# The second attention of a two-layer kernel: twenty places for exponentials and value products in two groups

## The chip, the cores and the metric

The kernel runs on one core of a Trainium2 chip. The metric is the device time of one execution in microseconds. The kernel before took 1574.3 us (median of three runs, 1573.12 to 1575.83).

## The reference

Two batches of 1024 tokens of width 256 pass through four blocks, each followed by a residual sum and a layer norm: a differential attention, a gated feed-forward layer with a Walsh-Hadamard transform, a second attention, and a mixture of experts. Only the second attention matters here:

```python
q = split_heads(x @ Wq + bq)          # 16 heads of 16
k = split_heads(x @ Wk + bk)
v = split_heads(x @ Wv + bv)
attn = jnp.einsum('bhqd,bhkd->bhqk', q, k) / jnp.sqrt(jnp.float32(HEAD_DIM))
attn = attn + alibi                   # a slope per head times the key's place
attn = jnp.where(causal, attn, jnp.finfo(jnp.float32).min)
p = jax.nn.softmax(attn, axis=-1)
out = jnp.einsum('bhqk,bhkd->bhqd', p, v).transpose(0, 2, 1, 3).reshape(Bx, Tx, C)
return out @ Wo + bo
```

## The kernel before

The second attention works on eight pairs of heads in each batch. Scores are computed twice. First with the query rows on the partitions, in 18 pieces a0 to a17 of 512 columns: VectorE reduces each to negated row maxima (`row_max`, lines 2087 and 2091), and after piece a17 finishes them (`max_cols`, the token m0 for the first half of the rows and m1 for the second; its last instruction is line 2105). TensorE turns the maxima (`max_rows`, line 1204, tokens n0 and n1) and ScalarE copies them into rows of the query stack `QS` (line 1613). Then the scores are computed again with keys on the partitions, in 18 transposed pieces t0 to t17 (line 1224), and since the maxima are rows of the stack, ScalarE can take the exponential of each at once (`weights1`, line 1621) into a place of 512 columns in `PT`. POOL sets the future keys of the diagonal blocks to zero (`cut_future`, line 2421).

The value products (line 1246) read those places. They come in ten rounds; each round is four matmuls on four column tiles of the array of 32 columns each, all summed in bank 6. Rounds are collected in groups (`ROUNDS_V`); ahead of a group TensorE waits for the exponentials and cuts of all its pieces, and behind it `pv1_done` frees the places that no later group needs (`V_LAST`). In the last group of a pair the sums are complete, ScalarE copies them out (token c0, line 1632), TensorE turns them (o0, line 1259), and VectorE divides (lines 2115 and 2122).

The banks set what waits for what: row pieces use banks 0 to 2 in turn, so piece a(j) waits until VectorE has done a(j-3) (line 1183); transposed pieces use banks 3 to 5, so t(j) waits until ScalarE has done t(j-3) (line 1214). Bank 7 serves n0, n1 and o0 in turn. An exponential waits for the group that frees its place (line 1619).

The order of every engine is one list that is written out by hand, `slot1(p)`: each engine walks through it and does its own part of each token. In slot p the a, m and n tokens belong to pair p+1, the t and v tokens to pair p, and the w, c and o tokens (the last value group and the output) to pair p-1. Slot 0 has no w, c and o, and its first four t pieces are in another list, `FIRST1`; slot 7, for the last pair, has no a, m and n; behind it stand w, c and o alone. So slots 1 to 6 of each batch have the full order.

The transposed x, `XT_h` and `XT_l` (line 115), is read by the projections ahead of the attention's pairs and written again after the layer norm that follows the attention.

Of the kernel before, what the change touches and what calls it, by code (L numbers as in the profile page):

```python
# [24 lines left out]
F32 = mybir.dt.float32  # L25
# [4 lines left out]
ACT = mybir.ActivationFunctionType  # L30
# [3 lines left out]
P = 128  # L34
B, T, HID = 2, 1024, 256
NT = T // P
KC = HID // P
HALF = 512
# [26 lines left out]
PIECES1, TURNED1, FIRST_HALF = 18, 18, 5  # L65
RING1 = 3
PT_COLS = 12 * 512
A_FREE = 1024
ROUNDS_V = (2, 2, 3, 3)
GROUPS_V = len(ROUNDS_V)  # L70
MAX_ROW = 0
SHIFT1 = 96.0
MAX_COLS = SLOT1 + 2
SCALE1 = float(D1 ** -0.5)
# [20 lines left out]
def build(nc, d):  # L95
    with ExitStack() as ctx:
        program(nc, d, ctx)


def program(nc, d, ctx):  # L100
    def sem(name):
        return ctx.enter_context(nc.semaphore(name))

    def sb(name, shape, dt=F32, scope=ctx):
        return scope.enter_context(nc.sbuf_tensor(name, shape, dt))
# [6 lines left out]


    X = sb("X", [P, NT, ROW])
    XT_h = sb("XT_h", [P, KC, T], F32R)
    XT_l = sb("XT_l", [P, KC, T], F32R)
    ident_r = sb("ident_r", [P, P], F32R)
# [95 lines left out]
    Vs = sb("Vs", [P, NT, HEADS1, 32], F32, s)  # L213
# [28 lines left out]
    with ExitStack() as s:  # L242
        QK_h = sb("QK_h", [P, 4, T], F32R, s)
        QK_l = sb("QK_l", [P, 4, T], F32R, s)
        PT = sb("PT", [P, PT_COLS], F32, s)
# [152 lines left out]
    t_used = sem("t_used")  # L398
# [19 lines left out]
    def tile(i, n=P):  # L418
        return slice(i * n, (i + 1) * n)
# [61 lines left out]
    def bank1(i):  # L481

        return ps[i // 2][:, tile(i % 2, HALF)]

    def slot1(p):

        order = """a0 a1 a2 t0 t1 t2 a3 w3 c0 a4 t3 t4 a5 t5 a6 a7 t6 o0 a8 t7 a9 a10 t8 t9 v0 a11 m0 t10 a12  # L490
                   a13 v1 t11 t12 a14 t13 a15 t14 n0 a16 a17 t15 v2 m1 t16 t17 n1""".split()
        tokens = [(x.rstrip("0123456789"), int(x.lstrip("abcdefghijklmnopqrstuvwxyz"))) for x in order]
        late = (("w", GROUPS_V - 1), ("c", 0), ("o", 0))
        if p == 0:
            return [t for t in tokens if t not in late and (t[0] != "t" or t not in FIRST1)]
        if p == PAIRS1 - 1:
            return [t for t in tokens if t[0] not in ("a", "m", "n")]
        return list(late) if p == PAIRS1 else tokens
# [33 lines left out]
    def x_bank(k, j):  # L532

        return ps[X_BANKS[k][j // 2]][:, tile(j % 2, HALF)]
# [46 lines left out]
    for j, piece in enumerate(T_PIECES):  # L581
        at = 0
# [4 lines left out]
    def diagonals(j):  # L587

        starts = itertools.accumulate([z - a for n, kb, a, z in T_PIECES[j]], initial=0)
        return [at // P for at, (n, kb, a, z) in zip(starts, T_PIECES[j]) if a == kb * P]  # L590
# [3 lines left out]
    def v_rounds(c):  # L594


        if c in (0, 3):
            n = 0 if c == 0 else 1
            return [(0, n, 0), *((kb, 1 - n, 3) for kb in range(2)), (1, n, 0), *((kb, 1 - n, 3) for kb in range(2, NT))]
        n = c - 1  # L600
        return [*((kb, n, 1) for kb in range(4)), *((kb, 1 - n, 2) for kb in range(6))]

    def v_group(k):

        first = sum(ROUNDS_V[:k])
        return [(r, c, *v_rounds(c)[r]) for r in range(first, first + ROUNDS_V[k]) for c in range(4)]

    def v_needs(k):
        return {T_AT[n, kb, q][0] for r, c, kb, n, q in v_group(k)}

    V_LAST = [max(k for k in range(GROUPS_V) if j in v_needs(k)) for j in range(TURNED1)]
    PT_SLOTS = PT_COLS // HALF

    def pt_free(p, j):

        g = TURNED1 * p + j - PT_SLOTS
        return None if g < 0 else GROUPS_V * (g // TURNED1) + V_LAST[g % TURNED1]

    def pt_slot(p, j):
        return (TURNED1 * p + j) % PT_SLOTS * HALF  # L620

    def n_level(j):
        return max(2 * (a // HALF) + n + 1 for n, kb, a, z in T_PIECES[j])
# [19 lines left out]
    def _(sp):  # L643
# [89 lines left out]
        def store(b):  # L733
            for q in range(STORES):
                sp.wait_ge(ln_done, LN_B * b + LN_B - NT + (q + 1) * (NT // STORES))
                t = slice(q * (NT // STORES), (q + 1) * (NT // STORES))
                sp.dma_start(d["out"][b].rearrange("(t p) n -> p t n", p=P)[:, t], X[:, t, 0:HID]).then_inc(out_done, 16)

# [21 lines left out]
        for b in range(B):  # L760
# [6 lines left out]
            sp.wait_ge(out_done, 16 * STORES * b + 1)  # L767
            sp.dma_start(X[:, :, 0:HID], d["x"][b].rearrange("(t p) n -> p t n", p=P)).then_inc(xd_in, 16)
            if b == 0:
# [53 lines left out]
    def _(pe):  # L823
# [7 lines left out]
        def transpose_x(b, k, h):  # L831

            for j in (2 * h, 2 * h + 1):
# [6 lines left out]
                for c in range(KC):  # L840
                    for r in range(2):
                        mm = nc.tensor.transpose(x_bank(k, j)[:, c * 2 * P + r * P:c * 2 * P + (r + 1) * P],  # L842
                                                 (X if k else Xn)[:, 2 * j + r, tile(c)], ident[:] if b or k else ident_raw[:])
                mm.then_inc(xt_ps, 1)
# [384 lines left out]
        def attn1_pair(b, p):  # L1229
            G = PAIRS1 * b + p  # L1230

            def weigh_values(p, k):

                G = PAIRS1 * b + p
                pe.wait_ge(t_used, TURNED1 * G + max(v_needs(k)) + 1 + RING1)
                if p < PAIRS1 - 1:
                    pe.wait_ge(p_cut, len(CUT) * (G - b) + sum(j <= max(v_needs(k)) for j in CUT))
                if k == 0:
                    pe.wait_ge(ots_done, G + 1)
                if k == 0 and p == 0:  # L1240
                    pe.wait_ge(vb_done, NT * b + NT)
                for r, c, kb, n, q in v_group(k):
                    cut = P if kb == 2 * q + 1 else 0
                    j, off = T_AT[n, kb, q]
                    at = pt_slot(p, j) + off
                    mm = nc.tensor.matmul(bank1(6)[32 * c:32 * c + 32, n * 2 * P + cut:(n + 1) * 2 * P],  # L1246
                                          Vs[:, kb, 2 * p + n, :], PT[:, at + cut:at + 2 * P], start=r == 0, stop=True,
                                          skip_group_check=True, tile_position=(0, 32 * c))
                mm.then_inc(pv1_done, 1)

            def output(G):

                pe.wait_ge(ots_done, G + 2)
                if p < PAIRS1:
                    pe.wait_ge(n_done, 4 * G + 8)
                else:
                    pe.wait_ge(o1_done, G)
                for blk in range(4):
                    mm = nc.tensor.transpose(bank1(7)[:, tile(blk)], OTs[:, tile(blk)], ident[:])
                mm.then_inc(o_ps, 1)  # L1260

            for kind, n in slot1(p):
                if kind == "a":
                    score_piece(b, p + 1, n)
                elif kind == "t":
                    score_piece_t(b, p, n)
                elif kind == "n":
                    max_rows(b, p + 1, n)
                elif kind == "v":
                    weigh_values(p, n)  # L1270
                elif kind == "w":
                    weigh_values(p - 1, n)
                elif kind == "o":
                    output(G - 1)
# [84 lines left out]
    def _(act):  # L1359
# [254 lines left out]

        def weights1(b, p, n):

            free, at = pt_free(p, n), pt_slot(p, n)
            if free is not None:
                act.wait_ge(pv1_done, GROUPS_V * PAIRS1 * b + free + 1)
            act.wait_ge(t_ready, TURNED1 * (PAIRS1 * b + p) + n + 1)  # L1620
            nc.scalar.activation(PT[:, at:at + HALF], bank1(RING1 + n % RING1), ACT.Exp, scale=SCALE1).then_inc(t_used, 1)  # L1621

        def attn1_pair(b, p):
            G = PAIRS1 * b + p
# [83 lines left out]
    def _(dve):  # L1708
# [8 lines left out]
        def residual(b, k, t, y):  # L1717
            return nc.vector.tensor_tensor(X[:, t, 0:HID], y, X[:, t, 0:HID], ALU.add)

        def stats(b, k, n, order=tuple(range(NT))):  # L1720
            dve.wait_ge(z_done, LN_B * b + NT * k + n + 1)
            t = order[n]
            nc.vector.bn_stats(st[:, t, :], X[:, t, 0:HID]).then_inc(ln_st, 1)

# [7 lines left out]
        def layernorm(b, k, h):  # L1732
# [5 lines left out]
            for t in range(4 * h, 4 * h + 4):  # L1738
                nc.vector.tensor_scalar(X[:, t, 0:HID], X[:, t, 0:HID], mv[:, t, 0:1], rstd[:, t:t + 1], ALU.subtract,
                                        ALU.mult).then_inc(ln_done, 1)  # L1740
# [571 lines left out]
    def _(pool):  # L2312
# [102 lines left out]
        def cut_future(G, p, j):  # L2415

            blocks = diagonals(j)
            at = pt_slot(p, j)
            part = PT[:, at:at + HALF].rearrange("p (k c) -> p k c", c=P)[:, blocks[0]:blocks[-1] + 1:max(1, blocks[-1])]
            pool.wait_ge(t_used, TURNED1 * G + j + 1 + RING1)  # L2420
            nc.gpsimd.affine_select(part, part, pattern=[[0, len(blocks)], [1, P]], compare_op=ALU.is_ge, fill=0.0, base=0,  # L2421
                                    channel_multiplier=-1).then_inc(p_cut, 1)
# [171 lines left out]
```

## Time and profile before

| | |
|---|---|
| median of three runs | 1574.3 us |
| the profiled execution | 1573.3 us, of which span 1571.6 us |
| TensorE matmuls busy | 1494.7 us, 95% of the span |
| VectorE busy | 1048.3 us, 67% |
| ScalarE busy | 946.8 us, 60% |
| GpSimd busy | 746.5 us, 47% |
| value products (line 1246) | 1280 matmul records |
| exponentials (line 1621) | 288, 155.1 us busy |

PE is TensorE's matmul, PEld its weight load, DVE VectorE, ACT ScalarE, POOL GpSimd. The span runs from the first to the last instruction of the profiled execution; its time is a little longer. The two second attentions lie at about 501 to 646 us and 1275 to 1420 us of the span. An f32 matmul leaves two records, so the 640 value products have 1280.

### The profile page before, as it was taken

How to read it: one execution, taken by the hardware profiler on the slowest of the kernel's cores; microseconds unless marked ns; L12 is line 12 of the kernel's file. 1: busy time of each engine (PE TensorE's matmuls, PEld its weight loads, DVE VectorE, ACT ScalarE, POOL GpSimd, SP SyncE). 2: the span in 40 equal slices, each digit the busy share in tenths (PEclk: the TensorE clock that was granted, in tenths of full speed). 3: DMA queues.
4: the chain of work that ended last, by engine and by line, in shares of the span. 5: the costliest groups of instructions: out<-in, count | busy, mean ns of one | idle time of the engine just before them, and what ended most of it. 6: DMA issues, size and time to landing. Idle time of an engine off the chain costs nothing.

```text
span 1571.6 us, 30896 instructions
## 1 busy us (share of the span) xinstructions
PE 1494.7 (95%) x10366; PEld 1291.2 (82%) x10366; DVE 1048.3 (67%) x2838; ACT 946.8 (60%) x2060; POOL 746.5 (47%) x785
## 2 busy tenths in 40 slices
PE   8999999999999999898899999999999989999885
PEld 7889989898888676687888898998988866767784
DVE  6667666676636888474576776766766478866655
ACT  5767565676534677542667566666664447775352
POOL 3747646576451222461546375655766222244531
PEclk9999999999999999999999999999999999999998
DMA  4110000102211331223220200000031133313233
GB/s 138 35 68 5 15 30 1 40 4 92 63 52 32 67 59 40 98 80 128 79 84 15 81 5 16 28 13 27 5 112 52 42 61 59 51 48 115 80 114 107
DMA packets 48197, 88.03 MB, mean 56 GB/s; under 512 B 9600, under 2 KB 30480, under 8 KB 46928
## 3 DMA queue, kind: packets, MB, share of 16 engines
q1 hardware_dynamic: 43552, 75.28, 16.7%
q0 software_dynamic: 3744, 10.26, 1.8%
q8 instruction: 75, 1.23, 0.3%
q10 hardware_dynamic: 768, 0.79, 0.2%
q14 instruction: 58, 0.48, 0.1%
HBM read 60.18 MB, written 19.76 MB: 51 GB/s over the span
## 4 chain that ended last, share of the span: by engine, by line
PE 79%; DVE 11%; ACT 4%; issue 4%; POOL 1%; DMA 0%; another core or an unknown queue 0%; DVEq 0%; ACTq 0%; SPq 0%; POOLq 0%
PE ps L414 20%; PE ps L416 19%; PE ps L415 19%; PE ps L1246 5%; PE ps L1224 4%; PE ps L952 4%; PE ps L1186 4%; PE ps L878 2%; DVE E L1842 1%; ACT PT L1621 1%; DVE PT_l L1826 1%; DVE masked L2087 1%; PE ps L842 1%; DVE nmax_part L2091 1%; DVE X L1982 1%
## 5 line engine op out<-in xcount | busy, mean ns | idle before, releaser
L1459 ACT ACTIVATE E<-E,nmax 128x128 f32<-128x128 f32 (+7 forms) x256 | 198.9, 777 | 123.3 <-DVE nmax L1842 120.8
L2361 POOL TENSOR_SCALAR E<-E,mixc 128x128 f32<-128x128 f32 (+7 forms) x128 | 96.3, 752 | 230.6 <-DVE mixc L1820 230.3
L1621 ACT ACTIVATE PT<-ps 128x512 f32<-128x512 f32 x288 | 155.1, 601 | 61.1 <-PE ps L1224 60.1
L414 PE MATMUL ps<-V_h,PT_h 128*128 128x256 f32 x576 | 165.1, 287 | 4.0 <-DVE O L1831 4.0
L416 PE MATMUL ps<-V_h,PT_l 128*128 128x256 f32 x576 | 162.8, 283 | 0.0
L415 PE MATMUL ps<-V_l,PT_h 128*128 128x256 f32 x576 | 162.6, 282 | 0.0
L1842 DVE CUSTOM_DVE_ANT_1 E<-ps,causal 128x768 f32<-128x768 f32 (+3 forms) x128 | 130.6, 1020 | 33.0 <-PE ps L416 31.7
L414 PE MATMUL ps<-K_h,Q_h 128*128 128x512 f32 (+3 forms) x384 | 141.0, 367 | 1.6 <-DVE Q_l L1764 1.3
L2421 POOL TENSOR_SCALAR_AFFINE_SELECT PT<-PT 128x256 f32<-128x256 f32 (+1 forms) x140 | 50.2, 364 | 178.6 <-ACT PT L1621 177.4
L416 PE MATMUL ps<-K_h,Q_l 128*128 128x512 f32 (+3 forms) x384 | 133.3, 347 | 0.0
L415 PE MATMUL ps<-K_l,Q_h 128*128 128x512 f32 (+3 forms) x384 | 133.0, 346 | 0.0
L2087 DVE CUSTOM_DVE_ANT_0 masked<-ps,causal 128x128 bf16<-128x128 f32 (+3 forms) x256 | 110.3, 487 | 32.6 <-PE ps L1186 32.4
L1826 DVE TENSOR_TENSOR PT_l<-ps,PT_h 128x128 fp32r<-128x128 f32 (+7 forms) x128 | 96.8, 756 | 38.7 <-ACT PT_h L1439 37.9
L1186 PE MATMUL ps<-KS,QS 128*128 128x512 f32 (+3 forms) x384 | 114.4, 374 | 2.9 <-DVE nmax L2087 1.3
L414 PEld LDWEIGHTS ps<-V_h,PT_h 128*128 128x128 f32 x576 | 109.3, 190 | 6.4 <-issue 3.0
L2364 POOL TENSOR_TENSOR E<-E,E 128x384 f32<-128x384 f32 (+3 forms) x80 | 108.5, 1357 | 6.7
L415 PEld LDWEIGHTS ps<-V_l,PT_h 128*128 128x128 f32 x576 | 109.4, 190 | 1.2
L416 PEld LDWEIGHTS ps<-V_h,PT_l 128*128 128x128 f32 x576 | 109.3, 190 | 0.0
L1224 PE MATMUL ps<-QS,KS 128*128 128x512 f32 (+3 forms) x384 | 107.9, 358 | 0.4 <-ACT QS L1613 0.4
L414 PE MATMUL ps<-XT_h,Fw_h 128*128 128x512 f32 x256 | 103.0, 402 | 3.6 <-DVE rank L2197 1.9
L416 PE MATMUL ps<-XT_h,Fw_l 128*128 128x512 f32 x256 | 101.5, 396 | 0.8 <-issue 0.7
L415 PE MATMUL ps<-XT_l,Fw_h 128*128 128x512 f32 x256 | 101.2, 395 | 0.5 <-issue 0.5
(271 smaller groups left out, 4638.7 us busy)
## 6 DMA issues: line engine op xcount, KB each, us to landing
Wa_raw<-in_wa SPq DMA_DIRECT2D x8, 1024.0 KB, 4.9
Fw_raw<-in_fa SPq DMA_DIRECT2D x32, 256.0 KB, 2.6
E_raw<-in_fe SPq DMA_DIRECT2D x8, 768.0 KB, 7.7
xs<-in_xs SPq DMA_DIRECT2D x2, 2967.0 KB, 12.6
Wa_raw<-in_wo SPq DMA_DIRECT2D x8, 512.0 KB, 3.5
yg<-ys SPq DMA_DIRECT2D x8, 512.0 KB, 5.9
xg<-xs SPq DMA_DIRECT2D x6, 645.0 KB, 7.8
KS<-QK_h SPq DMA_DIRECT2D x56, 64.0 KB
```

The costliest lines, as they stand in the source:

```text
L414: nc.tensor.matmul(out, a_h, b_h, start=start, stop=False, **kw)
L415: nc.tensor.matmul(out, a_h, b_l, start=False, stop=False, **kw)
L416: return nc.tensor.matmul(out, a_l, b_h, start=False, stop=stop, **kw)
L1186: mm = nc.tensor.matmul(bank1(j % RING1)[:, at:at + z - a], QS[:, 2 * (p % Q_PAIRS) + n, tile(i)], KS[:, p % K_PAIRS, a:z], start=at == 0, ...
L1224: mm = nc.tensor.matmul(bank[:, at:at + z - a], KS[:, p % K_PAIRS, tile(kb)], QS[:, 2 * (p % Q_PAIRS) + n, a:z], start=not diagonal and k ...
L1459: nc.scalar.activation(e[:, 0:w], e[:, 0:w], ACT.Exp, scale=-1.0, bias=nmax[:, s % 4, m:m + 1], accum_out=lsum[:, s % 4, m:m + 1]).then_in ...
L1621: nc.scalar.activation(PT[:, at:at + HALF], bank1(RING1 + n % RING1), ACT.Exp, scale=SCALE1).then_inc(t_used, 1)
L1826: nc.vector.tensor_tensor(PT_l[n % 2][:, 0:w], pt_bank(n, last)[:, 0:w], PT_h[n % 2][:, 0:w].bitcast(F32), ALU.subtract).then_inc(pt_lo, 1)
L1842: nc.vector.tensor_tensor_reduce(out=negated, in0=scores, in1=added, scale=-1.0, scalar=3e38, op0=ALU.add, op1=ALU.min, accum_out=nmax[:, ...
L2087: ins = nc.vector.tensor_tensor_reduce(out=masked[:, j % RING1, cols], in0=scores, in1=causal[:, CAUSAL - (z - a):], scale=-1.0, scalar=3e ...
L2361: nc.gpsimd.tensor_scalar(e2, e2, mixc[:, n % 4:n % 4 + 1], 1.0, ALU.mult, ALU.mult).then_inc(mix_scaled, 1)
L2364: nc.gpsimd.tensor_tensor(e1, e1, e2, ALU.add).then_inc(p_ready, 1)
```

## The change

`ROUNDS_V` becomes (5, 5): the ten rounds of value products of a pair stand in two groups, and the order is written anew: v0 (rounds 0 to 4) stands between a14 and t13, and w1 (rounds 5 to 9 of the pair before) where w3 stood. The groups v0 (between t9 and a11), v1 (between a13 and t11) and v2 (between t15 and m1) of before are gone from their places. The places for exponentials become 20: the 12 of `PT` and 8 in `PT_more`, which lies over the memory of `XT_h` and `XT_l`.

```diff
-ROUNDS_V = (2, 2, 3, 3)
+ROUNDS_V = (5, 5)
...
     X = sb("X", [P, NT, ROW])
+    with ExitStack() as r:
+        PT_more = sb("PT_more", [P, 2 * KC * T], F32, r)
     XT_h = sb("XT_h", [P, KC, T], F32R)
     XT_l = sb("XT_l", [P, KC, T], F32R)
...
-        order = """a0 a1 a2 t0 t1 t2 a3 w3 c0 a4 t3 t4 a5 t5 a6 a7 t6 o0 a8 t7 a9 a10 t8 t9 v0 a11 m0 t10 a12
-                   a13 v1 t11 t12 a14 t13 a15 t14 n0 a16 a17 t15 v2 m1 t16 t17 n1""".split()
+        order = """a0 a1 a2 t0 t1 t2 a3 w1 c0 a4 t3 t4 a5 t5 a6 a7 t6 o0 a8 t7 a9 a10 t8 t9 a11 m0 t10 a12 a13 t11
+                   t12 a14 v0 t13 a15 t14 n0 a16 a17 t15 m1 t16 t17 n1""".split()
...
-    PT_SLOTS = PT_COLS // HALF
+    PT_OWN, XT_SLOTS = PT_COLS // HALF, KC * T // HALF
+    PT_SLOTS = PT_OWN + 2 * XT_SLOTS
...
-    def pt_slot(p, j):
-        return (TURNED1 * p + j) % PT_SLOTS * HALF
+    def pt_piece(p, j, a=0, z=HALF):
+
+        slot = (TURNED1 * p + j) % PT_SLOTS
+        if slot < PT_OWN:
+            return PT[:, slot * HALF + a:slot * HALF + z]
+        slot -= PT_OWN
+        return PT_more[:, slot * HALF + a:slot * HALF + z]
```

The value products, the exponentials and the cuts take their places from `pt_piece` instead of `pt_slot`; nothing else differs.

## Rows read from the trace of the kernel before

**Rows 1.** The page, part 1: busy us of each engine, share, instructions.

```profile
PE 1494.7 (95%) x10366; PEld 1291.2 (82%) x10366; DVE 1048.3 (67%) x2838; ACT 946.8 (60%) x2060; POOL 746.5 (47%) x785
```

**Rows 2.** Busy time by window, one full pair, n1 to n1.

```profile
core 0: us, PE busy (x) PEld busy (x) DVE busy (x) ACT busy (x) POOL busy (x), PEclk, DMA share, GB/s
549.80:565.66 15.86, 15.63 (x142) 11.15 (x141) 13.19 (x48) 12.21 (x23) 4.24 (x11) 1.00 0.32 55
```

**Rows 3.** All waits of ScalarE, 549.8 to 629.1 us: total, times, longest.

```profile
ACT PT L1621 <- PE ps L1224: 17.8, 30, 1.1
```

**Rows 4.** TensorE's matmuls in order of time: start, us, line, count [idle before].

```profile
549.80 0.60 PE L1204 MATMUL ps<-ident_r,nmax_cols 128*66 128x128 f32 x4
...
553.35 0.50 PE L1186 MATMUL ps<-KS,QS 128*128 128x512 f32 x1
...
557.47 1.07 PE L1246 MATMUL ps<-PT,Vs 128*32 128x256 f32 x16
558.47 0.50 PE L1186 MATMUL ps<-KS,QS 128*128 128x512 f32 x1
558.80 0.40 PE L1224 MATMUL ps<-QS,KS 128*128 128x512 f32 x1
...
559.65 0.86 PE L1246 MATMUL ps<-PT,Vs 128*32 128x256 f32 x16
560.44 0.73 PE L1224 MATMUL ps<-QS,KS 128*128 128x512 f32 x2
561.00 0.45 PE L1186 MATMUL ps<-KS,QS 128*128 128x128 f32 x2
561.29 0.39 PE L1224 MATMUL ps<-QS,KS 128*128 128x512 f32 x1
561.53 0.40 PE L1186 MATMUL ps<-KS,QS 128*128 128x256 f32 x2
...
562.02 0.60 PE L1204 MATMUL ps<-ident_r,nmax_cols 128*66 128x128 f32 x4
562.38 0.71 PE L1186 MATMUL ps<-KS,QS 128*128 128x512 f32 x2
562.93 0.45 PE L1224 MATMUL ps<-QS,KS 128*128 128x128 f32 x2
563.61 1.50 PE L1246 MATMUL ps<-PT,Vs 128*32 128x256 f32 x24 [0.23 <-POOL PT L2421]
565.04 0.79 PE L1224 MATMUL ps<-QS,KS 128*128 128x128 f32 x4
565.66 0.60 PE L1204 MATMUL ps<-ident_r,nmax_cols 128*66 128x128 f32 x4
```

**Rows 5.** VectorE in order of time, the same pair.

```profile
550.83 0.29 DVE L2087 CUSTOM_DVE_ANT_0 masked<-ps,causal 128x128 bf16<-128x128 f32 x1 [1.77 <-PE ps L1186]
...
553.99 0.69 DVE L2087 CUSTOM_DVE_ANT_0 masked<-ps,causal 128x512 bf16<-128x512 f32 x1 [0.40 <-PE ps L1186]
...
554.63 1.89 DVE L2091 TENSOR_REDUCE nmax_part<-ps 128x1 f32<-128x512 f32 x3
...
557.13 2.57 DVE L2091 TENSOR_REDUCE nmax_part<-ps 128x1 f32<-128x512 f32 x4
...
561.60 0.29 DVE L2087 CUSTOM_DVE_ANT_0 masked<-ps,causal 128x128 bf16<-128x128 f32 x1 [0.34 <-PE ps L1186]
...
563.00 0.69 DVE L2087 CUSTOM_DVE_ANT_0 masked<-ps,causal 128x512 bf16<-128x512 f32 x1
...
564.75 0.17 DVE L2105 SCALAR_TENSOR_TENSOR nmax_cols<-nmax,nmax_cols 128x8 fp32r<-128x8 f32 x1
```

**Rows 6.** TensorE's weight loads in order of time, at a10.

```profile
556.57 0.19 PEld L1186 LDWEIGHTS ps<-KS,QS 128*128 128x128 f32 x1 [0.34 <-DVE nmax_part L2091]
```

**Rows 7.** All engines in order of time, a batch's first n1.

```profile
518.39 0.17 DVE L2105 SCALAR_TENSOR_TENSOR nmax_cols<-nmax,nmax_cols 128x8 fp32r<-128x8 f32 x1
...
518.61 0.63 PE L1204 MATMUL ps<-ident_r,nmax_cols 128*66 128x128 f32 x4 [0.63 <-DVE nmax_cols L2105]
...
519.68 0.29 DVE L2087 CUSTOM_DVE_ANT_0 masked<-ps,causal 128x128 bf16<-128x128 f32 x1 [1.12 <-PE ps L1186]
```

More of the change, by code:

```diff
@@ L1244, in weigh_values @@
                     j, off = T_AT[n, kb, q]
-                    at = pt_slot(p, j) + off
                     mm = nc.tensor.matmul(bank1(6)[32 * c:32 * c + 32, n * 2 * P + cut:(n + 1) * 2 * P],
-                                          Vs[:, kb, 2 * p + n, :], PT[:, at + cut:at + 2 * P], start=r == 0, stop=True,
+                                          Vs[:, kb, 2 * p + n, :], pt_piece(p, j, off + cut, off + 2 * P), start=r == 0, stop=True,
                                           skip_group_check=True, tile_position=(0, 32 * c))
@@ L1615, in weights1 @@
         def weights1(b, p, n):
-            free, at = pt_free(p, n), pt_slot(p, n)
+            free = pt_free(p, n)
             if free is not None:
@@ L1620, in weights1 @@
             act.wait_ge(t_ready, TURNED1 * (PAIRS1 * b + p) + n + 1)
-            nc.scalar.activation(PT[:, at:at + HALF], bank1(RING1 + n % RING1), ACT.Exp, scale=SCALE1).then_inc(t_used, 1)
+            nc.scalar.activation(pt_piece(p, n), bank1(RING1 + n % RING1), ACT.Exp, scale=SCALE1).then_inc(t_used, 1)
         def attn1_pair(b, p):
@@ L2417, in cut_future @@
             blocks = diagonals(j)
-            at = pt_slot(p, j)
-            part = PT[:, at:at + HALF].rearrange("p (k c) -> p k c", c=P)[:, blocks[0]:blocks[-1] + 1:max(1, blocks[-1])]
+            part = pt_piece(p, j).rearrange("p (k c) -> p k c", c=P)[:, blocks[0]:blocks[-1] + 1:max(1, blocks[-1])]
             pool.wait_ge(t_used, TURNED1 * G + j + 1 + RING1)
```

## The prediction

> **What bounds the kernel now.** I read the page first: TensorE is busy for 95% of the span, VectorE for 67%, ScalarE for 60% [rows 1]. The change lies in the second attention only, so the stage has to be read by itself. There the order repeats, and the 12 pairs with a full order (slots 1 to 6 of each batch) all take 15.86 us from one n1 to the next (549.80 to 565.66 in the pair shown) [rows 4]. In such a pair TensorE is busy for 15.63 of 15.86 us, VectorE for 13.19, ScalarE for 12.21 [rows 2]. The reader is to see two things: TensorE has almost no visible slack, and VectorE, which reduces each score piece from a ring of three banks, has only 2.67 us. Who shortens TensorE's work by more than 2.67 us meets VectorE even if VectorE is never starved.
>
> The waits of the same stretch come next. In five pairs ScalarE's exponentials waited 30 times, always for transposed scores and never for a value group that frees a place [rows 3]. So 12 places are enough for the order of before, and 8 more save no time by themselves; they only allow value products to come later.
>
> The third view is TensorE's order of time over one pair [rows 4], with the same for VectorE [rows 5]. From here on 0 is the first transpose of n1, at 549.80.
>
> **What a value group costs.** A round is two passes (an f32 matmul leaves two records). v0 (two rounds, four passes of 256 columns) holds the engine from 557.47 to 558.47, 1.00 us; v2 (six passes) from 563.61 to 565.04, 1.43 us; so a pass is 0.215 us and a group has 0.14 us beside its passes [rows 4]. v1, with two passes of 128 columns among four, takes 0.79, so a short pass is 0.11. Ahead of v1, t10, a12 and a13 take 0.85 us where their columns need about 0.76 (0.24, 0.23, 0.29): 0.09 at entry. Behind a group the first matmul takes 0.33 instead of 0.23 us (558.47 to 558.80): 0.10. A group thus costs 0.33 us that its products don't need. Two groups fewer are 0.66 us a pair.
>
> The Trainium skill, page "TensorEngine Tiling (Array Packing)", section Key Properties, says that a change of tiling mode drains TensorE. The trace agrees, with the 0.33 us above; by this rule alone, 32 groups fewer would be 10.6 us less, and that is the first rival below.
>
> A group of five rounds has eight long passes and two short ones: 8 x 0.215 + 2 x 0.11 + 0.14 = 2.08 us. Of the 15.86 us, 0.30 are a wait ahead of v2 (563.61, where t15 at 562.93 with its 0.29 and the entry end at 563.31) and 0.17 one at a10 [rows 4, 6]; the new pair would need 15.86 - 0.47 - 0.66 = 14.73 us if TensorE never waited.
>
> **The change, walked through one pair.** It does wait, because a score piece needs a bank that VectorE has read three pieces earlier, and VectorE has to be fed during the long groups.
>
> 1. *w1 in place of w3.* Four long passes more before a4: 0.86 us. a4's matmul moves from 3.55 (553.35) to 4.41, and VectorE reads it 0.64 later (553.35 to 553.99), at 5.05 [rows 4, 5]. Nothing else is behind: t0 to t2 and a3 are issued before, and a0 to a3 are done on VectorE well ahead of it, which idles about 1.3 us. ScalarE's copy c0 waits for the same group; it has t0 to t2 to do meanwhile.
> 2. *VectorE from a4 to a10.* Unbroken in the trace: a8 starts 3.14 us after a4 (553.99 to 557.13), then about 0.61 us a piece. So a8 starts at 8.19, a9 at 8.80, a10 at 9.41; a13 ends 7.27 after a4 (561.60 less its 0.34 of idle), at 12.32, and a14 near 13.0 [rows 5].
> 3. *v0 is gone between t9 and a11.* TensorE would be at a11 at 8.44 (the old v0's 7.67, less its entry, 0.86 later). But a11 needs a8's bank: a10 was issued 0.73 us after the start of a7's reduction (555.84, two pieces of 0.605 after 554.63) [rows 5, 6]. So a11 comes at 8.92, a12 at 9.53, a13 at 10.14. The old v0 and v1 filled just this time.
> 4. *To the new v0.* a13 after a wait 0.39, t11 and t12 0.46, a14 0.29, entry 0.09: v0 starts at 11.37 and t13 at 13.45 [rows 4].
> 5. *VectorE starves.* t13 takes 0.33 behind a group, a15 is issued at 13.78 and reaches VectorE about 0.54 later (its halves end 0.40 after its start, 561.53, and a4 was read 0.14 after its matmul's end), at 14.32: 1.3 us idle after a14. From t13 to n0 is 0.73 us (561.29 to 562.02) and 0.10 more behind a group, then 0.36 to a16: 14.64 [rows 4]. VectorE starts on a16 0.64 later, at 15.28, and from there to the end of m1 is 1.92 (563.00 to 564.92) [rows 5]: 17.20.
> 6. *n1 waits.* It needs m1. TensorE has left a16, a17 (0.55), t15 (0.29), t16 and t17 (0.52), and v2 is no longer among them, so it stands at n1 at 16.00 and waits 1.2 us; behind it in the queue are n1 and all of the next pair's scores. The first n1 of a batch shows this wait as it is: L2105 ends at 518.56, n1 starts at 518.61, and VectorE has its next piece at 519.68, 1.12 us after it stopped [rows 7].
> 7. The next a0 is read at 17.20 + 1.12 = 18.32; in the old pair it is read at 1.03 (550.83). The period is 17.29 us: VectorE's 13.19 plus some 4.1 us in which it has nothing to read.
>
> So +1.43 us a pair, 12 times: +17.2 us. POOL's cuts and the exponentials are no new condition: v0 now needs pieces 0 to 6 and stands behind t12, w1 needs what w3 needed. The 8 new places add no instruction; their memory is the transposed x's, which TensorE reads for the last time ahead of t0 and which is written again after the attention, so this costs nothing.
>
> Two stretches are bounded only. Slot 0 has no w and no output, so VectorE is ahead there: from -0.66 (two groups less) to +0.57 (the steady difference less 0.86). The last pair has no reductions; its last group follows the last exponential, +0.86 for four more passes at most, and -0.66 at best. I take 0 for both, as gain and cost lie equally near; for two batches together they can shift the sum from -2.6 to +2.9 us.
>
> The profiled execution took 1573.3 us (span 1571.6), 1.0 below the median 1574.3. Sum: 1573.3 + 17.2 = 1590.5, and 1591.5 as a median, which I name.
>
> The Trainium skill, page "Perfetto Trace Analysis", section Optimization Strategy, advises interleaving work when the most-contended engine changes over time. The trace agrees so far as v0, v1 and v2 now stand where VectorE lags; the size comes from the walk.
>
> **Rivals.**
> *A, TensorE is the bound (faster).* If VectorE keeps up, each pair takes 14.73 us: 12 x -1.13 = -13.6, with up to 0.66 for each of the four other pairs: 1558 to 1561. For it: 15.63 of 15.86 us busy. Against it: VectorE would have to idle less than 14.73 - 13.19 = 1.54 us a pair, and two blocks of 2.08 us, each behind a ring of at most three pieces, and the turn m1, n1, a0 take more than that. It turns faster than now from 2.67 us of idle down. The Trainium skill, page "Perfetto Trace Analysis", section Identifying the Most-Contended Engine, says to optimise that engine first, which would be TensorE here and gives this time.
> *B, n1's wait is hidden (no change).* If VectorE reaches m1's end before 16.0, the waits at a11 to a13 remain and the period is 16.0: +1.7 us, 1576. For it: in the old pair m1 ends at 15.12, 0.7 ahead of n1. Against it: step 5, where a15 can't be read before v0 is over.
> *C, ScalarE is late as well (slower still).* c0 now waits for w1, 0.86 us longer, and the next pair's t3 to t5 are read behind it on ScalarE; if their three banks fill up, TensorE waits for them, up to another 0.86 a pair, 10.3 in all: 1602. Against it: ScalarE has 15.86 - 12.21 = 3.65 us of slack in the old pair [rows 2].
>
> **Chances.** The forecast 0.77, with a range of its own of 1584 to 1597: 0.25 us a pair either way in steps 2 to 6 (3 us), and the bounds of the two other stretches. A 0.09, B 0.06, C 0.08. A change under 0.2% (3 us) is about what a measurement of this kernel can tell from none. Faster 0.10, within 0.2% 0.06, slower 0.84. The range 1578 to 1600 leaves out A and B below and most of C above.
>
> **What would show it.** In the profile after: n1 to n1 in a full pair 17.3 us; each pair's value products in two blocks of 2.1 us; TensorE at L1204 released by VectorE's L2105 about 1.2 us late in each pair; waits at L1186 for reductions just behind t9; VectorE busy 13.2 us of the pair and idle about 4; no exponential waiting for a value group. I am wrong if VectorE's idle time before its masked reductions does not grow by more than 1 us a pair, or if n1 never waits.

## The result and the profile after

The changed kernel takes 1590.48 us (median of 8 runs, 1587.47 to 1594.47) beside 1574.1 us of the kernel before (8 runs): a ratio of 1.0106, 95% interval 1.009 to 1.0122. It is slower by about 1.1%. The forecast was 1591.5 us, with a range of 1584 to 1597. The profiled execution after took 1588.5 us, of which span 1586.7.

The engines' work is the same as before [rows 1]; only the span is longer. Part 1 of the page of the changed kernel:

```profile
PE 1495.3 (94%) x10366; PEld 1290.3 (81%) x10366; DVE 1049.4 (66%) x2838; ACT 948.2 (60%) x2060; POOL 745.2 (47%) x785
```

The full pair has grown from 15.86 us [rows 2] to 17.44 in the pair shown (17.41 to 17.44 over the 12). The window of one full pair, n1 to n1, with the columns of rows 2:

```profile
552.58:570.02 17.44, 15.72 (x140) 11.07 (x141) 13.29 (x48) 12.44 (x24) 4.23 (x12) 1.00 0.29 50
```

VectorE's work is 13.19 us in the old pair and 13.29 in the new; what has grown is the rest of the pair, from 2.67 to 4.15 us. TensorE's busy time, 15.72 us, tells nothing of this: 90% still looks full.

The line numbers move up by six to eight: L1186 is now L1194 (score pieces), L1204 L1212 (n0, n1), L1224 L1232 (transposed pieces), L1246 L1253 (value products), L1621 L1628 (exponentials), L2421 L2427 (POOL's cuts), L2087 and L2091 L2094 and L2098 (reductions), L2105 L2112 (end of m1). The waits of TensorE and of VectorE in the five pairs from 552.58 to 639.7 us (total, times, longest):

```profile
PE ps L1212 <- DVE nmax_cols L2112: 6.5, 5, 1.3
PE ps L1194 <- DVE nmax_part L2098: 1.6, 5, 0.3
```

```profile
DVE masked L2094 <- PE ps L1194: 19.2, 15, 1.4
```

The same wait of VectorE in five pairs of the kernel before, 549.8 to 629.1 us:

```profile
DVE masked L2087 <- PE ps L1186: 12.1, 15, 1.8
```

n1 now waits for m1 once in each pair, 1.3 us every time; in the old pair it never did. VectorE idles 19.2 us in five pairs, three times in each: those are the three places of the walk. That is 3.84 of the 4.15 us; the rest lies in gaps too short for this view. The wait has grown by 1.42 us a pair; the prediction called itself wrong if it did not grow by more than 1 us.

Part of TensorE's waiting doesn't show as idle time, because a matmul's record still runs while the next weight load waits. The waits of the weight loads of score pieces for reductions, five pairs after, then five before:

```profile
PEld ps L1194 <- DVE nmax_part L2098: 9.0, 20, 0.8
```

```profile
PEld ps L1186 <- DVE nmax_part L2091: 3.8, 10, 0.4
```

That is one reason why TensorE's busy time stays where it was, although two groups a pair are gone.

TensorE's and VectorE's rows of the new pair, in order of time, show VectorE's three gaps and the wait at n1 one by one; 0 is n1 at 552.58:

```profile
552.58 0.60 PE L1212 MATMUL ps<-ident_r,nmax_cols 128*66 128x128 f32 x4 [1.30 <-DVE nmax_cols L2112]
...
557.00 0.50 PE L1194 MATMUL ps<-KS,QS 128*128 128x512 f32 x1
...
561.52 0.50 PE L1194 MATMUL ps<-KS,QS 128*128 128x512 f32 x1 [0.31 <-DVE nmax_part L2098]
...
563.95 0.64 PE L1253 MATMUL ps<-PT_more,Vs 128*32 128x256 f32 x8
...
566.03 0.50 PE L1232 MATMUL ps<-QS,KS 128*128 128x512 f32 x1
...
567.19 0.71 PE L1194 MATMUL ps<-KS,QS 128*128 128x512 f32 x2
...
570.02 0.60 PE L1212 MATMUL ps<-ident_r,nmax_cols 128*66 128x128 f32 x4 [1.31 <-DVE nmax_cols L2112]
```

```profile
557.64 0.69 DVE L2094 CUSTOM_DVE_ANT_0 masked<-ps,causal 128x512 bf16<-128x512 f32 x1 [1.25 <-PE ps L1194]
...
560.78 2.47 DVE L2098 TENSOR_REDUCE nmax_part<-ps 128x1 f32<-128x512 f32 x4
...
566.91 0.42 DVE L2094 CUSTOM_DVE_ANT_0 masked<-ps,causal 128x256 bf16<-128x256 f32 x1 [1.40 <-PE ps L1194]
...
567.82 0.69 DVE L2094 CUSTOM_DVE_ANT_0 masked<-ps,causal 128x512 bf16<-128x512 f32 x1
...
569.57 0.30 DVE L2112 SCALAR_TENSOR_TENSOR nmax_cols<-nmax,nmax_cols 128x8 fp32r<-128x8 f32 x1
571.05 0.29 DVE L2094 CUSTOM_DVE_ANT_0 masked<-ps,causal 128x128 bf16<-128x128 f32 x1 [1.18 <-PE ps L1194]
```

The reader is to see a4 at 557.00 behind the long w1, read after 1.25 us without work; a11 at 561.52, held for its bank; v0 from 563.95 to 566.03; a15 read at 566.91 after 1.40 us without work; n1 at 570.02; and the next a0 at 571.05, 1.18 us after m1. In [rows 5] the corresponding gaps are 0.40, 0.34 and 1.77 us; the last one is shorter now because n1 starts as soon as m1 is done.

### The profile page after: what moved, and what is told of

Read it like the earlier page. It is cut to its first block, busy times and chain, and to the rows that moved or that the text cites. A ratio compares the mean times of both kernels' runs of the same rounds, so it can differ in the third digit from the quotient of the medians.

```text
span 1586.7 us, 30852 instructions
## 1 busy us (share of the span) xinstructions
PE 1495.3 (94%) x10366; PEld 1290.3 (81%) x10366; DVE 1049.4 (66%) x2838; ACT 948.2 (60%) x2060; POOL 745.2 (47%) x785
## 4 chain that ended last, share of the span: by engine, by line
PE 75%; DVE 16%; issue 4%; ACT 4%; ACTq 1%; POOL 0%; DMA 0%; DVEq 0%; SPq 0%; POOLq 0%
PE ps L416 20%; PE ps L418 19%; PE ps L417 19%; PE ps L1253 4%; DVE nmax_part L2098 4%; PE ps L960 4%; DVE masked L2094 3%; PE ps L1194 2%; PE ps L1232 2%; PE ps L886 2%; DVE E L1849 1%; DVE PT_l L1833 1%; PE ps L850 1%; DVE X L1989 1%; PE ps L1086 1%
## 5 line engine op out<-in xcount | busy, mean ns | idle before, releaser
L2094 DVE CUSTOM_DVE_ANT_0 masked<-ps,causal 128x128 bf16<-128x128 f32 (+3 forms) x256 | 111.1, 487 | 52.9 <-PE ps L1194 51.1
L1194 PE MATMUL ps<-KS,QS 128*128 128x512 f32 (+3 forms) x384 | 119.2, 381 | 8.1 <-DVE nmax_part L2098 3.8
L1628 ACT ACTIVATE PT<-ps 128x512 f32<-128x512 f32 x176 | 96.3, 598 | 43.2 <-PE ps L1232 42.6
L1232 PE MATMUL ps<-QS,KS 128*128 128x512 f32 (+3 forms) x384 | 103.7, 354 | 0.5 <-ACT QS L1620 0.4
L1934 DVE TENSOR_TENSOR Hf<-ps,silu_g 128x512 f32<-128x512 f32 x64 | 44.2, 690 | 87.6 <-PE ps L418 73.5
```

What stands on the lines that cost most here:

```text
L1194: mm = nc.tensor.matmul(bank1(j % RING1)[:, at:at + z - a], QS[:, 2 * (p % Q_PAIRS) + n, tile(i)], KS[:, p % K_PAIRS, a:z], start=at == 0, ...
L1232: mm = nc.tensor.matmul(bank[:, at:at + z - a], KS[:, p % K_PAIRS, tile(kb)], QS[:, 2 * (p % Q_PAIRS) + n, a:z], start=not diagonal and k ...
L1628: nc.scalar.activation(pt_piece(p, n), bank1(RING1 + n % RING1), ACT.Exp, scale=SCALE1).then_inc(t_used, 1)
L2094: ins = nc.vector.tensor_tensor_reduce(out=masked[:, j % RING1, cols], in0=scores, in1=causal[:, CAUSAL - (z - a):], scale=-1.0, scalar=3e ...
```

## The experiments

The theory (S) is that of the forecast: VectorE is starved by the long value groups and by the turn from m1 over n1 to a0. The rivals are M, that the exponentials' second memory is slow; G, that long groups cost by themselves wherever they stand; and W, that the long last group alone makes up the loss. All kernels have the 20 places. Ratios are to the kernel before on the same chip.

| kernel | groups | full pair, us | VectorE busy in it, us | rest, us | ratio to before, 95% interval |
|---|---|---|---|---|---|
| before | 2, 2, 3, 3 | 15.86 | 13.19 | 2.67 | 1 |
| changed | 5, 5 | 17.44 | 13.29 | 4.15 | 1.0106 (1.009 to 1.0122) |
| places alone | 2, 2, 3, 3 | 15.86 | 13.18 | 2.68 | 0.9998 (0.9979 to 1.0017) |
| v0 ahead of m1 | 5, 5 | 16.39 | 13.14 | 3.25 | 1.0016 (0.9996 to 1.0037) |
| n1 later | 5, 5 | 16.65 | 13.20 | 3.45 | 1.0057 (1.0036 to 1.0077) |
| three groups | 2, 5, 3 | 15.53 | 13.15 | 2.38 | 0.9956 (0.9939 to 0.9974) |
| long last group | 2, 3, 5 | 15.86 | 13.26 | 2.60 | 0.9993 (0.9977 to 1.001) |
| long first group | 5, 2, 3 | 16.56 | 13.29 | 3.27 | 1.0072 (1.0049 to 1.0095) |
| three groups, t16 early | 2, 5, 3 | 15.35 | 13.24 | 2.11 | 0.9956 (0.9942 to 0.997) |
| no cut of t15 | 5, 5 | 17.30 | 13.16 | 4.14 | one run |

**Places alone.** Groups and order are put back, the places stay:

```diff
-ROUNDS_V = (5, 5)
+ROUNDS_V = (2, 2, 3, 3)
...
-        order = """a0 a1 a2 t0 t1 t2 a3 w1 c0 a4 t3 t4 a5 t5 a6 a7 t6 o0 a8 t7 a9 a10 t8 t9 a11 m0 t10 a12 a13 t11
-                   t12 a14 v0 t13 a15 t14 n0 a16 a17 t15 m1 t16 t17 n1""".split()
+        order = """a0 a1 a2 t0 t1 t2 a3 w3 c0 a4 t3 t4 a5 t5 a6 a7 t6 o0 a8 t7 a9 a10 t8 t9 v0 a11 m0 t10 a12
+                   a13 v1 t11 t12 a14 t13 a15 t14 n0 a16 a17 t15 v2 m1 t16 t17 n1""".split()
```

> The kernel before with the 20 places alone: groups and order as before. Theory S (VectorE is starved by the long value groups and by the turn from m1 over n1 to the next a0; the places cost nothing): the full pair stays at 15.86 us and the time within 3 us of 1574. Rival M (exponentials, cuts or value products are slower in the transposed x's memory): a longer pair, up to the changed kernel's 17.43 us and 1590, with longer instructions on the second memory than on the first.

Measured: 1573.94 us beside 1574.75, and 15.86 us a pair. The exponentials take the same time into either memory; the groups of five of its pairs by line (count, busy us, mean ns, idle before):

```profile
L1628 ACT ACTIVATE PT<-ps 128x512 f32<-128x512 f32 x52 | 28.4, 600 | 12.3 <-PE ps L1232 12.1
L1628 ACT ACTIVATE PT_more<-ps 128x512 f32<-128x512 f32 x38 | 20.5, 600 | 5.8 <-PE ps L1232 5.7
```

600 ns in both. M falls, and the places alone buy nothing.

**v0 ahead of m1.** One token of the changed order moves:

```diff
-                   t12 a14 v0 t13 a15 t14 n0 a16 a17 t15 m1 t16 t17 n1""".split()
+                   t12 a14 t13 a15 t14 n0 a16 a17 t15 v0 m1 t16 t17 n1""".split()
```

> The changed kernel with v0 moved from between a14 and t13 to between t15 and m1; still two groups of five rounds. Theory S: the group now runs while VectorE reduces a15 to a17 and makes m1, so n1 does not wait and VectorE is not starved in mid pair; only the waits at a11 to a17 for reductions and the later a4 remain: a pair of 16.4 us (16.1 to 16.6), some 1578 to 1582 in all, 9 to 12 us below the changed kernel. Rival G (a long group costs by itself, wherever it stands) and rival M: the pair stays at 17.4 us and the time near 1590.

Measured: 1578.02 us beside 1574.75, and 16.39 us a pair. VectorE's rows with idle time, one pair:

```profile
550.58 0.29 DVE L2094 CUSTOM_DVE_ANT_0 masked<-ps,causal 128x128 bf16<-128x128 f32 x1 [1.82 <-PE ps L1194]
...
554.60 0.69 DVE L2094 CUSTOM_DVE_ANT_0 masked<-ps,causal 128x512 bf16<-128x512 f32 x1 [1.25 <-PE ps L1194]
```

The gap in mid pair is gone, and so is the wait at n1; the gap at a4 stays, 1.25 us as in the changed kernel. The same ten rounds in the same two groups cost 1.05 us a pair less by the place of one of them. G falls. The pair is still 0.53 us longer than before, since the gap at a4 is 0.85 us wider and only the 0.34 us in mid pair are gone.

**n1 later.** n1 goes into the next pair's slot, behind a0 a1 a2 t0 t1 t2 (z1 is the same code for the slot's own pair; slot 0 leaves it out):

```diff
-        order = """a0 a1 a2 t0 t1 t2 a3 w1 c0 a4 t3 t4 a5 t5 a6 a7 t6 o0 a8 t7 a9 a10 t8 t9 a11 m0 t10 a12 a13 t11
-                   t12 a14 v0 t13 a15 t14 n0 a16 a17 t15 m1 t16 t17 n1""".split()
+        order = """a0 a1 a2 t0 t1 t2 z1 a3 w1 c0 a4 t3 t4 a5 t5 a6 a7 t6 o0 a8 t7 a9 a10 t8 t9 a11 m0 t10 a12 a13 t11
+                   t12 a14 v0 t13 a15 t14 n0 a16 a17 t15 m1 t16 t17""".split()
...
+                elif kind == "z":
+                    max_rows(b, p, n)
```

> The changed kernel with n1 alone moved: it stands in the next pair's slot behind a0 a1 a2 t0 t1 t2, so that the next pair's first pieces are not held up behind the wait for m1. Theory S: the wait of 1.3 us at n1 and VectorE's 1.18 us without a piece behind m1 both go; a pair of 16.1 us (15.9 to 16.4) and 1574 to 1578. Rivals G and M: 17.4 us and near 1590, since groups, places and all other orders stay.

Measured: 1581.63 us beside 1574.75, and 16.65 us a pair: 0.8 us less than the changed kernel, where 1.3 were expected; the time lies above its expected range as well. The wait at n1 and VectorE's gap behind m1 did go, but another wait took part of it. TensorE's weight loads of the next t1 and t2 in order of time, then ScalarE's exponentials (L1630 in this kernel) of t16, t17 and the next t0 to t2:

```profile
567.79 0.19 PEld L1232 LDWEIGHTS ps<-QS,KS 128*128 128x128 f32 x1 [0.30 <-issue]
568.22 0.30 PEld L1232 LDWEIGHTS ps<-QS,KS 128*128 128x128 f32 x2 [0.24 <-ACT PT_more L1630]
```

```profile
567.08 2.55 ACT L1630 ACTIVATE PT_more<-ps 128x512 f32<-128x512 f32 x5
```

t1 and t2 now come before ScalarE has read t16 and t17: v0 in mid pair holds the exponentials up too, and ScalarE works them off behind n0's two copies. VectorE then waits 1.75 us for a4 instead of 1.25. S holds for the wait that it names; its number was wrong, and the term that the expectation left out is ScalarE's.

**Three groups.** The long group stands where v2 stood, and t8 and t14 stand one place earlier, ahead of a10 and a15:

```diff
-ROUNDS_V = (5, 5)
+ROUNDS_V = (2, 5, 3)
...
+        order = """a0 a1 a2 t0 t1 t2 a3 w2 c0 a4 t3 t4 a5 t5 a6 a7 t6 o0 a8 t7 a9 t8 a10 t9 v0 a11 m0 t10 a12 a13
+                   t11 t12 a14 t13 t14 a15 n0 a16 a17 t15 v1 m1 t16 t17 n1""".split()
```

> Three groups (2, 5, 3) with the 20 places: the first and the last where the kernel before has them, the long one where v2 stood, ahead of m1, where VectorE has three pieces and m1 to do; t8 and t14 each one place earlier, ahead of a10 and a15, so that these two find their banks free. Theory S: no starvation is added and one group's 0.33 us and the waits at a10 and ahead of v2 go: a pair of 15.1 us (15.0 to 15.4) and 1565 (1563 to 1569), faster than the kernel before. Rival G (long groups cost by themselves): a pair above 15.86 us and over 1574.

Measured: 1567.21 us beside 1574.75, faster than the kernel before; but 15.53 us a pair, not 15.1. TensorE's weight loads behind a12, in order of time (of a13, t14 and a17):

```profile
558.32 0.30 PEld L1194 LDWEIGHTS ps<-KS,QS 128*128 128x128 f32 x2 [0.22 <-DVE nmax_part L2098]
559.86 0.19 PEld L1232 LDWEIGHTS ps<-QS,KS 128*128 128x128 f32 x1 [0.38 <-ACT PT L1628]
561.17 0.19 PEld L1194 LDWEIGHTS ps<-KS,QS 128*128 128x128 f32 x1 [0.22 <-DVE nmax_part L2094]
```

TensorE is at these three before their banks are free. At a13 this costs next to nothing; the other two show in TensorE's matmuls, from t13 and from a16 on:

```profile
559.47 0.89 PE L1232 MATMUL ps<-QS,KS 128*128 128x512 f32 x2
560.20 0.40 PE L1194 MATMUL ps<-KS,QS 128*128 128x256 f32 x2
...
560.79 0.89 PE L1194 MATMUL ps<-KS,QS 128*128 128x512 f32 x2
561.51 0.45 PE L1232 MATMUL ps<-QS,KS 128*128 128x128 f32 x2
```

t13 and t14 take 0.73 us where each needs 0.23 in a stream, and a16 and a17 take 0.72 instead of 0.55 [rows 4]. Together that is 0.44 us, which is the difference between 15.1 and 15.53. The expectation counted one group's 0.33 us as a gain and did not ask what that group had covered. That the missing v1 alone makes the two waits is not shown, as t14 also stands one place earlier.

**Three groups, t16 early.** t15 and t16 fill the wait at a17:

```diff
-                   t11 t12 a14 t13 t14 a15 n0 a16 a17 t15 v1 m1 t16 t17 n1""".split()
+                   t11 t12 a14 t13 t14 a15 n0 a16 t15 t16 a17 v1 m1 t17 n1""".split()
```

> Three groups (2, 5, 3) as in e4, with t15 and t16 ahead of a17, which waits for its bank in any case; t17 alone stays behind m1. Theory S: TensorE does t16 while it waits for VectorE, so n1 comes 0.3 us earlier and is still not held by m1: a pair of 15.27 us (15.2 to 15.45) against 15.53, and 1564 (1561 to 1568). Rival: VectorE's chain to m1 already holds n1, the pair stays at 15.5 us and 1567.

Measured: 15.35 us a pair, 0.18 less than without it, and 1568.7 us beside 1575.74: the same ratio as before the edit, 0.9956, and just above the expected 1561 to 1568. The pair is shorter; the whole time can't tell so little.

**Long last group, long first group.** Each half of the change alone:

```diff
+ROUNDS_V = (2, 3, 5)
+        order = """a0 a1 a2 t0 t1 t2 a3 w2 c0 a4 t3 t4 a5 t5 a6 a7 t6 o0 a8 t7 a9 a10 t8 t9 v0 a11 m0 t10 a12 a13 t11
+                   t12 a14 t13 a15 t14 n0 a16 a17 t15 v1 m1 t16 t17 n1""".split()
```

> One part of the change alone: the last group has five rounds in w's place, the other five stand as two rounds where the old v0 stood and three where v2 stood; 20 places. Theory S: a4 is 0.86 us later, but the slack that the old pair had between the end of m1 and n1 takes it up, and one group's 0.33 us is gone: a pair of 15.9 us (15.7 to 16.1), 1574 within 3 us. Rival W (the long last group alone makes up the changed kernel's loss, because ScalarE's copy c0 and all later pieces are 0.86 us later): 16.4 us or more, 1581 or more.

```diff
+ROUNDS_V = (5, 2, 3)
+        order = """a0 a1 a2 t0 t1 t2 a3 w2 c0 a4 t3 t4 a5 t5 a6 a7 t6 o0 a8 t7 a9 a10 t8 t9 a11 m0 t10 a12 a13 t11
+                   t12 a14 v0 t13 a15 t14 n0 a16 a17 t15 v1 m1 t16 t17 n1""".split()
```

> The other part alone: the first group has five rounds between a14 and t13, two rounds stand where v2 stood and three in w's place; 20 places. Theory S: VectorE has nothing to read for 1.4 us behind a14, n1 waits for m1, but a4 is where it was: a pair of 16.55 us (16.4 to 16.7) and 1582 (1580 to 1585). Together with the long last group alone it falls short of the changed kernel's 17.43, because the slack is used up by either. Rival W: 15.9 us or less and 1574.

Measured: 15.86 us a pair and 1575.57 beside 1575.74 for the long last group; 16.56 us and 1585.41 beside 1575.74 for the long first one, whose time is 0.4 us above its expected range. W falls. VectorE's rows with idle time, one pair each, first the long last group, then the long first one:

```profile
550.96 0.29 DVE L2094 CUSTOM_DVE_ANT_0 masked<-ps,causal 128x128 bf16<-128x128 f32 x1 [1.18 <-PE ps L1194]
...
554.97 0.69 DVE L2094 CUSTOM_DVE_ANT_0 masked<-ps,causal 128x512 bf16<-128x512 f32 x1 [1.25 <-PE ps L1194]
```

```profile
551.27 0.29 DVE L2094 CUSTOM_DVE_ANT_0 masked<-ps,causal 128x128 bf16<-128x128 f32 x1 [1.18 <-PE ps L1194]
...
554.43 0.69 DVE L2094 CUSTOM_DVE_ANT_0 masked<-ps,causal 128x512 bf16<-128x512 f32 x1 [0.39 <-PE ps L1194]
...
563.70 0.42 DVE L2094 CUSTOM_DVE_ANT_0 masked<-ps,causal 128x256 bf16<-128x256 f32 x1 [1.40 <-PE ps L1194]
```

Each gap belongs to one place: 1.25 us at a4 behind a last group of five rounds and 0.39 behind one of three, 1.40 behind a first group of five ahead of a15, 1.18 at a0 where n1 starts as soon as m1 is done (in these two kernels TensorE gets there at nearly the same moment and idles less than 0.1 us; the changed kernel alone waits 1.3). The old pair had 0.40, 0.34 and 1.77. Either half alone leaves something to give: the long last group takes 0.85 us more at a4 and gives back 0.59 at a0 and 0.34 in mid pair. With both there is nothing more to give, and the pair is 17.4.

**No cut of t15.** The changed kernel with one line changed, so that it leaves out POOL's cut of t15:

```diff
-    CUT = [j for j in range(TURNED1) if diagonals(j)]
+    CUT = [j for j in range(TURNED1) if diagonals(j) and j != 15]
```

> The changed kernel without POOL's cut of piece t15, so this leaves the future keys of two diagonal blocks in; nothing else differs. Theory P (the last instruction of m1, L2112, which reads two operands, is held while POOL's cut runs): L2112 takes 0.17 us instead of 0.30, and the pair 17.30 us instead of 17.43. Rival: the 0.30 us come from something else about the place; both stay.

Measured, in a single run: 17.30 us a pair, and L2112 takes 0.17 us in each. In the changed kernel the cut and L2112 end together; rows in order of time of all engines, first of the changed kernel, then without the cut:

```profile
569.45 0.41 POOL L2427 TENSOR_SCALAR_AFFINE_SELECT PT<-PT 128x256 f32<-128x256 f32 x1 [1.37 <-ACT PT L1628]
569.57 0.30 DVE L2112 SCALAR_TENSOR_TENSOR nmax_cols<-nmax,nmax_cols 128x8 fp32r<-128x8 f32 x1
```

```profile
568.05 0.17 DVE L2112 SCALAR_TENSOR_TENSOR nmax_cols<-nmax,nmax_cols 128x8 fp32r<-128x8 f32 x1
...
568.36 0.60 PE L1212 MATMUL ps<-ident_r,nmax_cols 128*66 128x128 f32 x4 [1.18 <-DVE nmax_cols L2112]
```

Its single time, 1595.95 us, is above the changed kernel's although its pairs are shorter; its stretch between the two attentions, from the first one's last o0 to the second one's first n1, took 650.9 us, the longest of ten profiles (640.6 to 650.9; 646.0 before, 641.9 after). What makes that stretch vary was not tried. For the same reason the pairs are the finer measure here than the time.

## Why the forecast came out

*What a value group costs.* v0 after holds TensorE from 563.95 to 566.03, the 2.08 us of the sum.

*Steps 1 to 4* hold: a4 is at 4.42 (4.41 in the walk) and read at 5.06 (5.05), a8's reduction starts at 8.20 (8.19), a11 is at 8.94 (8.92), v0 at 11.37 (11.37) and t13 at 13.45 (13.45).

*Step 5* holds for the gap, 1.40 us (1.3), for a15, which is read at 14.33 (14.32), and for a16's reduction at 15.24 (15.28). Its last term is mis-sized: from there to the end of m1 takes 2.05 us (567.82 to 569.87), not 1.92, because L2112 takes 0.30 us instead of 0.17. POOL's cut of t15 holds it up. In the order of before, this cut began 0.05 us behind that instruction in 11 of the 12 full pairs and did not hold it; in the new order it begins 0.12 us ahead. The prediction took POOL's cuts for no new condition; for the value groups that holds, for the end of m1 it does not. The experiment without that cut gives 17.30 us where the walk had 17.29; two other differences, a16's 0.04 and the turn's 0.06 us, nearly cancel.

*Steps 6 and 7* hold: n1 waits 1.3 us (1.2), and a0 is read 1.18 us after m1 (1.12). The period is 17.43, 0.14 above the walk: 12 pairs give +18.8 us, not +17.2.

*The bounded stretches* were taken as 0. From the first n1 to the second of a batch it is 15.35 us (15.32 before); the last pair's n1 to its output's transposes is 16.92 and 16.88 (17.23 and 16.96 before): with the first stretch that is -0.3 us in both batches together, well inside the bounds.

*The sum.* The two attentions are 18.5 us longer in the profiles; the medians differ by 16.4, with an interval of 14.2 to 19.2. The profiled span differs by 15.1 us, mainly since the stretch between the attentions was 4.1 us shorter in the profile after, which lies in its scatter. That the forecast came within 1.0 us of the median is in part luck: the walk fell 1.6 us short of the twelve pairs, and the rest of the kernel, which it took as unchanged, varies by more than that from run to run.

*Rivals.* A (TensorE is the bound) needed less than 1.54 us without work on VectorE; there are 4.15. It took TensorE for the fullest engine by its matmul records; by its weight loads it is busy 11.15 us of the old pair, less than VectorE's 13.19 [rows 2]. B needed m1 before n1; n1 waits. C (ScalarE late) doesn't show in the changed kernel: c0 waits 1.1 us for w1, but t3 is read as soon as it is there. It does show in the experiment that takes the wait at n1 away. What a group costs beside its passes is there after too: v0 takes the 2.08 us with its 0.14, and t13 behind it 0.34 us instead of 0.23 (566.03 to 566.37). That cost was saved twice a pair; TensorE spent what it gained, and more, in waits. The Trainium skill, page "TensorEngine Tiling (Array Packing)", section Key Properties, says that a change of tiling mode drains TensorE; that this cost is such a drain, and not the weight load behind a group, no run here shows.

## What to carry to other kernels

Where two engines pass pieces through a small ring, a block of other work on the first is free only as long as the second has read-ahead for it; ask of each such block what it covers before it is merged or moved. This was seen with one ring of three pieces; a longer ring was not tried. With three pieces of 0.6 to 0.7 us in the ring, a block of three rounds (1.22 us) left VectorE 0.4 us without work, a block of five (2.08 us) 1.25 to 1.40. The place for a long block is where the second engine has a chain of its own to end and the first would wait for it: with five rounds in one group there, one group fewer and two pieces moved, the kernel was faster than before by 0.44%.

## What was not expected of the hardware

A small VectorE instruction with two operands in SBUF was held while POOL cut a block of exponentials: L2112 took 0.30 instead of 0.17 us and ended 0.02 us after POOL's instruction, in each full pair. Where the cut was left out it took 0.17. What decides is which of the two starts first. In the kernel before, the cut began 0.05 us behind L2105 in 11 of the 12 full pairs (the first row, beside L2105 at 564.75 [rows 5]), and L2105 took its 0.17 us; in the one pair where the cut began 0.21 us ahead, it took 0.26:

```profile
564.81 0.41 POOL L2421 TENSOR_SCALAR_AFFINE_SELECT PT<-PT 128x256 f32<-128x256 f32 x1 [1.35 <-ACT PT L1621]
...
580.67 0.44 POOL L2421 TENSOR_SCALAR_AFFINE_SELECT PT<-PT 128x256 f32<-128x256 f32 x1 [1.34 <-ACT PT L1621]
580.88 0.26 DVE L2105 SCALAR_TENSOR_TENSOR nmax_cols<-nmax,nmax_cols 128x8 fp32r<-128x8 f32 x1
```

In the runs with the long last group and with three groups the cut begins ahead of L2107 instead, the first instruction of m1, which reads two operands in SBUF as well; that one takes 0.33 to 0.35 us there instead of 0.17 (medians of 14 pairs each). L2094, with one operand in SBUF and one in PSUM, takes 0.69 us for 512 columns with a cut beside it or without. The Trainium skill, page "GPSIMD Engine Reference", section Specifications, says that GpSimd shares its SBUF interface with VectorE, with contention where a VectorE instruction has two SBUF inputs; the trace agrees, with the times above. In the changed kernel it cost 0.13 us a pair because the instruction stood alone at the end of the chain that n1 waits for.
